# The last batch's tail: head groups inverted separately, scaling on ScalarE, last stages by tiles of 128 tokens

## The diff under test

The last pair of head groups is no longer merged. The first group is inverted and normalised in `o_n` while the second is still being computed; the second is inverted straight from PSUM into `o_raw`, with the other rows set to zero through `inv_den`. The projection then sums three products instead of two. In the quantisation of the last batch ScalarE multiplies and adds the rounding constant, tile by tile, and VectorE clips. Transposes, copies to bf16, products and the second half's residuals go by tiles of 128 tokens. The first product (`stage == 0`) stays where it was.

```diff
-                    sp.wait_ge(last_added, 1)
+                    sp.wait_ge(last_added, 2)
...
-            for i in range(2):
-                act.wait_ge(integers_t, i + 1)
-                nc.scalar.activation(y_qt[:, :, 2 * i * P:2 * (i + 1) * P],
-                                     scores[:, 2 + i, :].rearrange("p (c t) -> p c t", c=HC), ACT.Copy, bias=-MAGIC
-                                     ).then_inc(yqt_ready, 1)
+            def last_scales(i):
+                for k in (2 * i, 2 * i + 1):
+                    act.wait_ge(last_inv, i + 1)
+                    nc.scalar.activation(y_q[:, k, :], y_q[:, k, :], ACT.Copy, scale=y_inv[:, k:k + 1], bias=MAGIC
+                                         ).then_inc(last_scaled, 1)
+            def last_integers(k):
+                act.wait_ge(integers_t, k + 1)
+                nc.scalar.activation(y_qt[:, :, k * P:(k + 1) * P],
+                                     scores[:, k, 0:H].rearrange("p (c t) -> p c t", c=HC),
+                                     ACT.Copy, bias=-MAGIC).then_inc(last_copied, 1)
+            last_scales(0)
+            last_scales(1)
+            for k in range(KT):
+                last_integers(k)
...
-                if pair < 2 * B - 1:
-                    nc.vector.tensor_tensor(o_n[:, pair % 2, :], o_raw[:, :], inv_t[:, :], ALU.mult).then_inc(o_normed, 1)
-                else:
-                    for i in range(2):
-                        tokens = slice(i * HALF_S, (i + 1) * HALF_S)
-                        nc.vector.tensor_tensor(o_n[:, pair % 2, tokens], o_raw[:, tokens], inv_t[:, tokens], ALU.mult
-                                                ).then_inc(last_normed, 1)
...
+            def invert_one(src, e):
+                link(nc.vector.transpose(den_t[:, :], src))
+                by_half = den_t[:, :].rearrange("p (b e d) -> p b e d", e=2, d=D)
+                nc.vector.memset(inv_den[:, :, e], 0.0)
+                link(nc.vector.reciprocal(inv_den[:, :, 1 - e], by_half[:, :, e, 0]))
+                link(nc.vector.transpose(inv_t[:, :].rearrange("p (b e d) -> p b e d", e=2, d=D),
+                                         inv_den[:, :, :].unsqueeze(3).broadcast_to([P, S // DV, 2, D])))
+            def last_pair_first():
+                dve.wait_ge(o_saved, 2 * (2 * B - 1) + 1)
+                invert_one(den[:, :], 1)
+                nc.vector.tensor_tensor(o_n[:, 1, :], o_raw[:, :], inv_t[:, :], ALU.mult).then_inc(first_normed, 1)
+            def last_pair_second():
+                dve.wait_ge(pv_done, KT * 4 * B)
+                dve.wait_ge(first_normed, 1)
+                invert_one(o_acc[:, :], 0)
+                for i in range(2):
+                    tokens = slice(i * HALF_S, (i + 1) * HALF_S)
+                    nc.vector.tensor_tensor(o_raw[:, tokens], o_acc[:, tokens], inv_t[:, tokens], ALU.mult
+                                            ).then_inc(last_normed, 1)
...
-                                                   -INT8_MAX, ALU.mult, ALU.max)
...
-                nc.vector.tensor_scalar(y_q[:, two, :], y_q[:, two, :], INT8_MAX, MAGIC, ALU.min, ALU.add
...
+            def last_scales(i):
+                two = slice(2 * i, 2 * i + 2)
+                y, scale = y_q[:, two, :], y_scale[:, 1, two]
+                link(nc.vector.tensor_reduce(amax[:, two], y, AX.X, ALU.max, apply_absolute_value=True))
+                link(nc.vector.tensor_scalar(scale, amax[:, two], EPS_AMAX, 1.0 / INT8_MAX, ALU.max, ALU.mult))
+                nc.vector.reciprocal(y_inv[:, two], scale).then_inc(last_inv, 1)
+            def last_clipped_at(k):
+                dve.wait_ge(last_scaled, k + 1)
+                nc.vector.tensor_scalar(y_q[:, k, :], y_q[:, k, :], MAGIC - INT8_MAX, MAGIC + INT8_MAX, ALU.max, ALU.min
+                                        ).then_inc(last_clipped, 1)
+            def last_product(k):
+                if k == 0:
+                    dve.wait_ge(pool_stored, 16 * (B - 1))
+                dve.wait_ge(product_t, 2 + k + 1)
+                return nc.vector.scalar_tensor_tensor(res[:, k, :], scores[:, k, 0:H],
+                                                      y_scale[:, 1, k:k + 1], rhs_scale_row[:, :], ALU.mult, ALU.mult)
...
                     product(z, 0)
                     product(z, 1)
+                    last_pair_first()
...
-            add_second(2 * B - 1)
-            invert(2 * B - 1)
-            normalise(2 * B - 1)
-            for i in range(2):
-                add_skip(B - 1, i)
-                quantise(B - 1, i)
-            product(B - 1, 0)
-            product(B - 1, 1)
+            last_pair_second()
+            add_skip(B - 1, 0)
+            last_scales(0)
+            add_skip(B - 1, 1)
+            last_clipped_at(0)
+            last_clipped_at(1)
+            last_scales(1)
+            last_clipped_at(2)
+            last_clipped_at(3)
+            last_product(0)
+            link(last_product(1))
+            dve.sem_inc(res_ready, 1)
             dve.wait_ge(res_loaded, 16 * B)
-            nc.vector.tensor_tensor(res[:, 2:4, :], res[:, 2:4, :], x_res[:, 2:4, :], ALU.add).then_inc(last_added, 1)
+            for k in (2, 3):
+                link(last_product(k))
+                nc.vector.tensor_tensor(res[:, k, :], res[:, k, :], x_res[:, k, :], ALU.add).then_inc(last_added, 1)
...
-            def last_output(z, i, c):
-                if c == 0:
+            def last_output(z, i, stage):
+                if stage == 0:
                     pe.wait_ge(o_normed, 2 * z + 1)
                     pe.wait_ge(wd_ready, z + 1)
                     bank = claim("y", z, i)
                 else:
+                    bank = work[:, USE[("y", z, i)] % NW, :]
+                if stage == 1:
+                    pe.wait_ge(first_normed, 1)
+                if stage == 2:
                     pe.wait_ge(last_normed, i + 1)
-                    bank = work[:, USE[("y", z, i)] % NW, :]
                 for k in range(2):
                     tok = slice((2 * i + k) * P, (2 * i + k + 1) * P)
-                    last = nc.tensor.matmul(bank[:, k * H:(k + 1) * H], o_n[:, c, tok], w_demod[:, z % 2, c, :],
-                                            start=(c == 0 and k == 0), stop=(c == HC - 1 and k == 1))
-                last.then_inc(work_ready if c == 0 else product_t, 1)
+                    src = o_raw[:, tok] if stage == 2 else o_n[:, stage, tok]
+                    last = nc.tensor.matmul(bank[:, k * H:(k + 1) * H], src, w_demod[:, z % 2, min(stage, 1), :],
+                                            start=(stage == 0 and k == 0), stop=(stage == 2 and k == 1))
+                if stage == 0:
+                    last.then_inc(work_ready, 1)
+                elif stage == 2:
+                    last.then_inc(product_t, 1)
...
+            def last_transposed(k):
+                pe.wait_ge(last_clipped, k + 1)
+                for c in range(HC):
+                    last = transpose(scores[:, k, c * P:(c + 1) * P], y_q[:, k, c * P:(c + 1) * P])
+                last.then_inc(integers_t, 1)
+            def last_int_product(k):
+                pe.wait_ge(last_copied, k + 1)
+                for c in range(HC):
+                    last = nc.tensor.matmul(scores[:, k, 0:H], y_qt[:, c, k * P:(k + 1) * P],
+                                            rhs_q[:, c, :], start=(c == 0), stop=(c == HC - 1))
+                last.then_inc(product_t, 1)
...
-            def keep_busy(n):
-                for _ in range(n):
-                    nc.tensor.matmul(o_acc[:, 0:P], ones[:, :], ident[:, :], start=True, stop=True)
             z = B - 1
-            keep_clock(scores[:, 0, :], 12)
             last_output(z, 0, 1)
             last_output(z, 1, 1)
-            keep_busy(10)
-            quantised_transposed(z, 0)
-            keep_busy(7)
-            quantised_transposed(z, 1)
-            int_product(z, 0)
-            int_product(z, 1)
+            keep_clock(scores[:, 0, :], 1)
+            last_output(z, 0, 2)
+            last_output(z, 1, 2)
+            keep_clock(o_acc[:, :], 12)
+            last_transposed(0)
+            last_transposed(1)
+            keep_clock(o_acc[:, :], 4)
+            last_transposed(2)
+            last_transposed(3)
+            for k in range(KT):
+                last_int_product(k)
```

More of the change, by code:

```diff
@@ L241, in adaln_ffn_kernel @@
         last_added, integers_t, product_t = sem("last_added"), sem("integers_t"), sem("product_t")
+        first_normed, last_inv, last_scaled = sem("first_normed"), sem("last_inv"), sem("last_scaled")
+        last_clipped, last_copied = sem("last_clipped"), sem("last_copied")
         dve_step = sem("dve_step")
@@ L782, in normalise @@
                 dve.wait_ge(o_saved, 2 * pair + 2)
-                if pair < 2 * B - 1:
-                    nc.vector.tensor_tensor(o_n[:, pair % 2, :], o_raw[:, :], inv_t[:, :], ALU.mult).then_inc(o_normed, 1)
-                else:
```

(36 more changed lines are left out.)

## The computation

```python
attn = softmax(einsum('bhqd,bhkd->bhqk', q, k) * scale)
out  = einsum('bhqk,bhkd->bhqd', attn, v).transpose(0, 2, 1, 3).reshape(B, S, H)
out  = einsum('bsh,oh->bso', out, w_weight) * w_dc[:, None, :]
lhs  = out + skip                         # skip: a second product of the values
...
lhs_scale = maximum(max(abs(lhs), axis=2), 1e-12) / 127      # one per token
q_lhs = clip(round(lhs / lhs_scale), -127, 127).astype(int8)
acc   = dot(q_lhs, q_rhs)                 # int8, exact
out   = x + acc * lhs_scale * rhs_scale
```

## Baseline

| what | before |
|---|---|
| time, median of 3 runs (lowest to highest) | 422.87 us (422.8 to 424.1) |
| the profiled execution, its own time | 425.1 us |
| its span in the trace | 423.3 us |
| TensorE matmul busy | 406.2 us (96%) |
| ScalarE busy | 295.9 us (70%) |
| VectorE busy | 278.1 us (66%) |
| GpSimd busy | 106.3 us (25%) |
| chain of waits, whole span | TensorE 86%, VectorE 7%, ScalarE 3% |

### Profiler output for the unedited kernel

One profiled execution on the slowest core, in us unless ns is written; L12 is line 12 of the kernel. 1 busy time (PEld: TensorE's weight loads), 2 busy tenths in 40 slices (PEclk: granted clock), 3 DMA queues, 4 the chain that ended last, 5 costly groups with the idle time before them and its releaser, 6 DMA issues.

```text
span 423.3 us, 7589 instructions
## 1 busy us (share of the span) xinstructions
PE 406.2 (96%) x2542; PEld 216.5 (51%) x2542; DVE 278.1 (66%) x632; ACT 295.9 (70%) x343; POOL 106.3 (25%) x115
## 2 busy tenths in 40 slices
PE   8999899999999999999999999999999999999894
PEld 7785434454444554445544455454445544453363
DVE  7666387266865588477856788468847565648355
ACT  3526868858787787868787788677785878687811
POOL 7177023100320023502340042302350042011301
PEclk9869989999999999999999999999999999999999
DMA  5399527603684336622894246731782057502021
GB/s 170 109 139 133 129 43 131 129 9 99 119 130 112 99 67 133 165 82 75 135 151 108 100 96 129 181 101 39 135 174 62 38 125 136 142 0 101 3 98 50
DMA packets 29327, 44.19 MB, mean 104 GB/s; under 512 B 3880, under 2 KB 15144, under 8 KB 29256
## 3 DMA queue, kind: packets, MB, share of 16 engines
q1 hardware_dynamic: 27360, 38.84, 43.7%
q0 software_dynamic: 1040, 3.70, 2.6%
q10 hardware_dynamic: 880, 1.07, 1.4%
HBM read 14.17 MB, written 4.25 MB: 44 GB/s over the span
## 4 chain that ended last, share of the span: by engine, by line
PE 86%; DVE 7%; ACT 3%; issue 3%; POOL 0%; DVEq 0%; POOLq 0%
PE o_acc L1095 29%; PE scores L1081 19%; PE work L1146 12%; PE work L1123 10%; PE work L1206 6%; ACT probs L561 3%; PE work L1134 2%; PE scores L1123 2%; PE work L1249 1%; PE work L1058 1%; PE work L1235 1%; DVE q_stack L882 1%; PE work L1221 1%; PE work L1388 1%; DVE v_aug L702 1%
## 5 line engine op out<-in xcount | busy, mean ns | idle before, releaser
L561 ACT ACTIVATE probs<-scores 128x1024 f32<-128x1024 f32 x256 | 247.4, 1024 | 73.9 <-PE scores L1081 73.9
L1095 PE MATMUL o_acc<-probs,v_aug 128*32 128x512 f32 x1024 | 125.4, 605 | 0.3 <-issue 0.3
L1081 PE MATMUL scores<-q_stack,k_stack 50*128 50x512 f32 x512 | 96.7, 450 | 5.2 <-ACT probs L561 5.0
L1081 PEld LDWEIGHTS scores<-q_stack,k_stack 50*128 50x128 f32 x512 | 39.6, 184 | 77.4 <-ACT probs L561 61.4
L1095 PEld LDWEIGHTS o_acc<-probs,v_aug 128*32 128x32 f32 x1024 | 26.9, 110 | 60.9 <-issue 56.4
L1146 PE MATMUL work<-vs_w,x_t 128*128 128x512 f32 x192 | 51.6, 410 | 0.2 <-DVEq L962 0.2
L442 POOL TENSOR_TENSOR squares<-parts 128x512 bf16<-128x512 f32 x30 | 31.2, 1040 | 67.7 <-ACT parts L545 67.7
L702 DVE TENSOR_TENSOR v_aug<-work,rows 128x128 f32<-128x128 f32 x64 | 15.6, 286 | 45.1 <-PE work L1146 44.7
L1123 PE MATMUL work<-x_t,qk_w 128*128 128x512 f32 x168 | 43.0, 404 | 0.0
L1146 PEld LDWEIGHTS work<-vs_w,x_t 128*128 128x128 f32 x192 | 34.2, 188 | 15.8 <-issue 7.5
L450 POOL TENSOR_TENSOR res<-res,x_res 128x512 f32<-128x512 f32 x15 | 19.1, 1278 | 90.5 <-DVEq L848 90.5
(11 more groups left out here) (168 smaller groups left out, 445.9 us busy)
## 6 DMA issues: line engine op xcount, KB each, us to landing
q_stack<-parts SPq DMA_DIRECT2D x96, 128.0 KB, 3.9
k_stack<-parts SPq DMA_DIRECT2D x92, 128.0 KB, 4.0
x_res<-in_x_dram SPq DMA_DIRECT2D x8, 512.0 KB, 4.6
x_sb<-in_x_dram SPq DMA_DIRECT2D x7, 512.0 KB, 5.1
out_dram<-res POOLq DMA_DIRECT2D x7, 512.0 KB, 4.6
rows<-rows_dram SPq DMA_DIRECT2D x7, 384.0 KB, 4.2
rows<-in_cond_dram SPq DMA_DIRECT2D x8, 128.0 KB, 4.9
x_sb<-in_x_dram SPq DMA_DIRECT2D x2, 256.0 KB, 4.0
```

What stands on the lines that cost most here:

```text
L561: nc.scalar.activation(probs[:, r % RING, pair:pair + 2, :], scores[:, pair:pair + 2, :], ACT.Exp).then_inc(exp_done, 1)
L1081: last = nc.tensor.matmul(scores[:, 2 * (u % 2) + e, :], k_stack[top:top + ROWS, t % 2, head, kt * P:(kt + 1) * P], q_stack[top:top + ROWS ...
L1095: last = nc.tensor.matmul(o_acc[DV * j:DV * (j + 1), :], v_aug[:, kt, 4 * g + j, :], probs[:, r % RING, 2 * (j % 2) + j // 2, :], start=(k ...
```

## Forecast, written ahead of the run

TensorE was taken to bound the rounds, VectorE's chain the tail. Terms 1.4 + 0.6 - 0.1 were given as about 1.9 to 2.1 us, 0.5%; forecast 420.8 us, 420.0 to 421.7 us in 8 cases of 10.

## Timing with the edit

Change in run time: -0.33%.

| | before | after |
|---|---|---|
| time, median of 18 runs (lowest to highest; before: of 16 of them) | 423.1 us (422.14 to 426.78) | 421.67 us (420.8 to 422.93) |
| ratio, with 95% interval | 1 | 0.9967 (0.9952 to 0.9982) |
| span of the profiled execution | 423.3 us | 419.2 us |
| end of the last values matmul in it | 405.67 us | 403.51 us |
| from there to the end of VectorE's last add ("the tail") | 14.80 us | 13.10 us |

The change is faster by 0.33%, 1.4 us (0.0018 to 0.0048 of 423.1: 0.8 to 2.0 us). Two of the 18 runs of the kernel before were disturbed and took 496.91 and 1182.48 us; the range and the ratio leave them out, and without them its median is 423.0 us. The two spans differ by 4.1 us, but 2.16 us of that lie ahead of the tail, in a part that the change hardly touches; the comparison has to start at the last values matmul.

A forecast was written before the change was run, and what follows sets the result against it.

The forecast's parts named there:

- The inversion: After the last values matmul: two merging adds leave VectorE's chain, memset at zero net, first group's inversion free; 1.4 us gained.
- The scaling on ScalarE: Last batch's quantisation: first half's scaling leaves VectorE, 0.6 us gained; second half, with nothing hiding it, loses about 0.1 us.
- The last stage: Last transposes, copies, products: overlap by tiles offset by ScalarE's scaling before its copies and idle matmuls; even, last add remains.
- Comes off the end one for one: Tail after the last values: VectorE carries the chain almost alone, so time removed from it shortens the kernel equally.
- The rival: Tail: TensorE idles in a new gap, clock halves; 4.4 us lost against 2.0 won, about 425.3 us; chance of slower 0.03.

The follow-up runs named there:

- the rest alone: The changed kernel with the merged inversion and two-stage projection of the kernel before put back: 422.89 us beside 422.65 us, ratio 1.0004 (0.9988 to 1.0021).

## Afterwards

### Why the prediction was right in direction and too large

**What decided.** The kernel became faster, 423.1 to 421.67 us (ratio 0.9967, 0.9952 to 0.9982), because the last pair's denominators are no longer merged before they are inverted. That took VectorE's two adds, 0.75 and 0.66 us, off the chain between the last values matmul and the first projection: 3.71 us became 2.29 us. With the separate inversion alone the tail (last values matmul to VectorE's last add) was 13.37 us against 14.80 us before and 13.10 us with everything; with everything but the inversion it was 14.52 us and the time showed no gain (ratio 1.0004, 0.9988 to 1.0021). It is the traces that show this; the time with the inversion alone (ratio 0.9983, 0.9963 to 1.0002) agrees but does not settle it.

**The inversion: right.** The prediction took 1.4 us for the two merging adds, with the memset put at zero net, and the first group's inversion as free. Measured are 1.42 us. The first group's inversion ran from 397.00 to 399.48 us, in VectorE's idle time, and its projection at 403.39 us under the second inversion.

**The scaling on ScalarE: too small.** The prediction gave this stage 0.5 us (0.6 for the first half, less 0.1 for the second); it gave 0.83 us. This stage runs from the first projection matmul to the last transposes, 7.00 us before and 6.17 us after. In the first half ScalarE's two tiles took 0.92 us, longer than the 0.67 us skip add that should hide them, so only 0.48 us was won there (1.74 to 1.26 us from the first half's inverse scale to the second half's maximum); in the second only one tile's 0.52 us and one clip's 0.30 us stand on the chain, in place of 0.63 and 0.44 us, so 0.25 us was won where 0.1 us was to be lost. By the prediction's own terms, two tiles of 0.4 us and a clip of 0.25 us for 0.63 and 0.43 us, this half was even, not 0.1 us worse; what it missed is that the second tile's scaling hides behind the first tile's clip. The smaller steps between (the maximum began while the clip before it ended) gave the rest, 0.1 us. Of the gain of this stage ScalarE accounts for a part only: with the scaling back on VectorE and the tiles kept, the stage was 0.49 us longer, the last stage 0.17 us shorter, and the tail 13.42 us, 0.32 us more than with the change.

**The last stage: the step that failed.** The prediction counted the transposes, copies and products by tiles "as even" and let VectorE's last add stand unchanged. From the last transposes to VectorE's last end it became 0.55 us longer, 4.09 to 4.64 us. The change adds the third tile's residual on VectorE right behind its product, and that add now falls into GpSimd's 1.25 us add for the first half: it took 1.02 us, where the fourth tile's, with GpSimd idle, took 0.42 us. With GpSimd's add cut to one column of each tile the third tile's add took 0.42 us, the stage 4.04 us and the tail 12.50 us instead of 13.10 us. The collision costs 0.60 us, and without it the stage would have been as long as before. It was there before the change as well, only shorter: VectorE's one add of 512 columns overlapped GpSimd's by 0.30 us and took 0.85 us, where a multiply of that size without GpSimd took 0.69 us. So the forecast had this stage even by leaving the collision out on both sides; by these two times, an estimate, the tiles themselves cost about 0.1 us.

The Trainium skill's page "SBUF — State Buffer", section "Who interferes with whom", says that a VectorE instruction with two inputs in SBUF contends with a GpSimd instruction that reads SBUF, and one with at most one SBUF input, outside the modes in which one tensor takes both of VectorE's ports, does not; its section "SBUF: two separate sides" adds that the one that starts first holds the shared ports for its whole length. The traces agree: GpSimd's add began first, the add of `res` and `x_res` was held up, 1.02 for 0.42 us, and the product of PSUM with one SBUF row was not, 0.48 us beside GpSimd. The held add ended 0.28 us after GpSimd's (415.76 and 415.48 us). By that rule, as an estimate, it would have ended its own 0.42 us after GpSimd's, at 415.90 us: 0.14 us later than it did. A reader who knows that page prices the new add by GpSimd's end, not by its columns.

**The store: not in the sum.** From VectorE's last end to the end of the span it took 2.83 us before and 2.59 us after. It was 2.82 us in the second trace of the kernel before and 2.83 us with the inversion alone, and 2.5 to 2.6 us in every run with the residual by tiles. In the change the first store goes out about 1.1 us ahead of the second instead of 0.55 us; that the two stores hinder each other less is a reading, not tried by itself.

**The sum and the time.** The stages give 1.42 + 0.83 - 0.55 + 0.24 = 1.94 us, inside the 1.9 to 2.1 us of the prediction, but by two errors that cancel: 0.83 for 0.5 and -0.55 for 0, beside a store that was left out. The prediction's own terms add up to 1.4 + 0.6 - 0.1 = 1.9 us; its time of 420.8 us takes 2.1 us, the upper end, off the median of three runs, 422.87 us. The measured time fell by 1.4 us (0.8 to 2.0), two thirds of that, and 421.67 us lies at the upper edge of the 420.0 to 421.7 us given. "Comes off the end one for one" holds in the traces, but the time also holds the part ahead of the tail: in two executions of the kernel before the last values matmul ended at 405.67 and at 403.38 us. All of that scatter arises in the first 172 us: from GpSimd's first store on to the last values matmul every trace took 233.30 to 233.35 us, so the first group's inversion did not lengthen the rounds.

Why the times give less than the traces stays open. To the end of the span the traces give 1.94 us for the change and 1.98 us for its repeat, 1.43 us for the inversion alone and 0.57 us for the rest alone; the medians give 1.4, 1.35, 0.85 and -0.24 us. Each is 0.5 to 0.8 us short, all on one side, though two of them share the same runs of the kernel before. The first three figures of the traces lie inside the intervals of the times; 0.57 us lies just outside its own, which ends at 0.5 us faster. The kernel before timed against itself (ratio 1.0008, 0.9988 to 1.0028) is too coarse to say whether this is more than scatter.

**The rival did not come.** The prediction feared a new gap in which TensorE would fall to half its clock, and 2.4 us lost. TensorE's granted clock stayed at 1.00, its upper level, from the last projections to VectorE's last add, with 3.00 of 3.00 and 3.03 of 3.20 us busy in the two stretches from the first of the last projections to the transposes; nothing was lost to the clock there.

### What to carry to other kernels

When a last stage is cut into smaller pieces so that two engines can work side by side, look at what the other engine does in those very tenths of a microsecond: a VectorE add of two SBUF operands beside a GpSimd add cost 1.02 us for 0.42 us here, and put the stage 0.55 us behind. Taking two adds of 0.75 and 0.66 us off a chain that one engine carried alone shortened it in full, by 1.42 us; moving the scaling, 0.63 us in each half, to an idle engine shortened it by only 0.32 us for both halves together. Compare tails from a common event, not by spans: the spans of the two profiled executions differed by 4.1 us, of which the change made 1.94 us. And check where the scatter arises: here a landmark at 170 us separated it from everything that the change touches.

### What the runs showed that was not expected

The product of PSUM by an SBUF row took 0.48 us beside GpSimd's add and 0.47 us without it, while an add of two SBUF operands was held until just after GpSimd's end. That product began together with GpSimd's add. In the kernel before one such product began 0.07 us ahead of GpSimd's add and the next one inside it, and the two took as long as the two that ran without GpSimd:

```profile
417.58 0.89 DVE res L842 x2
...
418.60 0.89 DVE res L842 x2
```

GpSimd's add ran there from 418.67 to 419.92 us. So in these traces the collision goes with the instruction's operands, and not with both engines being busy.

The same program was granted different clocks in its first 37 us from one execution to the next (0.83 and 1.00 between 10 and 20 us, 0.80 and 0.90 between 20 and 37 us, in two runs of the kernel before), and reached the tail 2.29 us apart. Its tail was 14.80 us both times, and from GpSimd's first store at 170 us or so to the tail every trace took the same to 0.05 us.

VectorE's transpose of 128 x 512 read from PSUM took 0.72 us (0.70 us from SBUF in the kernel before), so inverting straight from PSUM cost 0.02 us.
